# First attention with keys ready for two more batches, weights rounded in pieces, groups of 3 and 5 batches, first steps transposed straight from X, and products with V in pairs

**Profiler page.** How to read it: one execution, slowest core, us unless ns; L and a number is a source line. 1 busy time by engine, 2 the same in 40 slices (tenths; PEclk the granted TensorE clock), 3 DMA queues, 4 the chain that set the end, 5 groups by cost and what they waited for, 6 DMA issues and landing times. The chain is left out here.

```text
span 467.6 us, 12850 instructions
## 1 busy us (share of the span) xinstructions
PE 396.0 (85%) x4296; PEld 327.5 (70%) x4296; DVE 391.8 (84%) x916; ACT 314.2 (67%) x879; POOL 255.5 (55%) x197
## 2 busy tenths in 40 slices
PE   3965376697889999999999999999999999998854
PEld 1753254476778878787888878787778787877744
DVE  4878437898989898989898989899999999996654
ACT  2554242658777877878797979797778787877511
POOL 2420427858464747484848475757575757573110
PEclk9976567899999999999999999999999999999887
DMA  5420211011040101112020111310202020202000
GB/s 190 161 68 1 45 47 56 0 59 31 25 107 34 52 37 47 58 26 72 19 72 28 56 39 45 105 46 30 68 28 67 28 67 28 58 29 58 17 8 22
DMA packets 25993, 23.79 MB, mean 51 GB/s; under 512 B 9541, under 2 KB 18927, under 8 KB 25967
## 3 DMA queue, kind: packets, MB, share of 16 engines
q1 hardware_dynamic: 25967, 23.45, 16.7%
HBM read 4.92 MB, written 1.05 MB: 13 GB/s over the span
## 5 line engine op out<-in xcount | busy, mean ns | idle before, releaser
L920 ACT ACTIVATE probs<-banks,nbias,sc 128x128 f32<-128x128 f32 x256 | 113.9, 463 | 68.2 <-DVE nbias L1199 68.2
L488 POOL TENSOR_TENSOR rnorm<-ssf,minus_half 128x16 f32<-128x16 f32 x32 | 93.4, 2920 | 106.6 <-DVE ssf L1183 106.6
L480 POOL TENSOR_TENSOR qrot<-rot_c,rot_s 128x512 f32<-128x512 f32 x32 | 40.7, 1272 | 29.9 <-DVE rot_s L1167 29.9
L920 ACT ACTIVATION_READ_ACCUMULATOR probs<-banks,nbias,sc 128x1 f32 x256 | 53.6, 209 | 0.0
L626 PE MATMUL banks<-wqkv_hi,hT_hi 128*128 128x512 f32 (+1 forms) x96 | 43.7, 455 | 6.3 <-ACT squares L912 3.8
L1164 DVE TENSOR_TENSOR rot_c<-banks,rot_tab 128x512 f32<-128x512 f32 x64 | 43.7, 683 | 1.8 <-PE banks L626 1.7
L1167 DVE TENSOR_TENSOR rot_s<-banks,rot_tab 128x512 f32<-128x512 f32 x64 | 43.5, 679 | 0.0
L707 PE MATMUL banks<-ident,probs 128*128 128x128 f32 x256 | 37.4, 279 | 5.5 <-ACT probs L920 4.2
L1176 DVE TENSOR_REDUCE ss<-squares 128x16 f32<-128x1024 f32 x32 | 38.8, 1212 | 2.4 <-ACT squares L912 2.1
L480 POOL TENSOR_TENSOR krot<-rot_c,rot_s 128x512 f32<-128x512 f32 x32 | 40.7, 1272 | 0.0
L912 ACT ACTIVATE squares<-banks 128x512 f32<-128x512 f32 x64 | 38.0, 602 | 3.8 <-DVE rot_s L1167 3.8
(11 more groups left out here) (117 smaller groups left out, 1064.9 us busy)
## 6 DMA issues: line engine op xcount, KB each, us to landing
V<-V_next SPq DMA_DIRECT2D x32, 256.0 KB, 2.3
xs<-X SPq DMA_DIRECT2D x16, 128.0 KB, 2.0
Vmix<-V_next SPq DMA_DIRECT2D x16, 128.0 KB, 2.3
Vmix<-V SPq DMA_DIRECT2D x16, 128.0 KB, 2.3
wqkv_sb<-in_L_ffn_wqkv_dram SPq DMA_DIRECT2D x2, 768.0 KB, 9.0
X<-a_xn SPq DMA_DIRECT2D x8, 128.0 KB, 2.6
out_dram<-wqkv_sb SPq DMA_DIRECT2D x8, 128.0 KB, 1.8
x_parts<-x_parts SPq DMA_DIRECT2D x16, 56.0 KB, 2.1
```

Source lines behind the costliest of these rows:

```text
L480: nc.gpsimd.tensor_tensor((qrot, krot)[which][t][:, :], rot_c[t][:, which, :], rot_s[t][:, which, :], ALU.add).then_inc((s_qrot, s_krot)[w ...
L488: nc.gpsimd.tensor_tensor(rnorm[t][:, :], ssf[:, :], minus_half[:, :], ALU.pow).then_inc(s_rnorm[t], 1)
L920: last = nc.scalar.activation(probs[t][:, h, :], bank_s[:, half, P * (h % 4):P * (h % 4) + P], ACT.Exp, bias=nbias[t][:, h:h + 1], scale=s ...
```

**Starting point.**

| what | value |
|---|---|
| median of 3 runs (lowest to highest) | 470.43 us (469.56 to 472.78) |
| profiled execution, its span | 469.41 us, 467.6 us |
| busy share PE, DVE, ACT, POOL | 85%, 84%, 67%, 55% |
| 30 to 60 us: granted PE clock | 0.57 and 0.54 in the two halves |
| 140 to 400 us: granted PE clock | 1.00 |
| exponentials of batches 5 and 6 of the first attention start at | 38.66 and 44.34 us |
| shares of the first four batches on VectorE | from 30.08 to 36.24 us |
| copies of V0_next to V0, one per step: first and last of 16 start at | 68.2 and 415.3 us |

**Computes.**

```python
def attn(x):                                   # "first attention"
    xs = x[:, global_idx, :]                   # even tokens of each segment of 128
    qh = xs.reshape(b, n_seg, k, 16, 8)
    scores = einsum('bsqhd,bskhd->bshqk', qh, qh) / sqrt(8)
    seg_out = einsum('bshqk,bskhd->bsqhd', softmax(scores), qh)
    a_os = seg_out.reshape(b, n_seg * k, d)
    den = a_os.sum(-1)
    return scatter_add(a_os * (den / sums_at_idx)[:, None])   # sums_at_idx is den here

def layer(x, ...):                             # twice
    q, k, v = split(shift_token(x) @ wqkv, 3)
    q, k = rotary_xpos(l2norm(q) * qs, l2norm(k) * ksc)
    x = x + local_attention(q, k, v) @ wo      # softmax over a window of 64 + 64 keys
    h = layernorm(shift_token(x)) * lg + lb
    a, g = split(h @ w1 + b1, 2)
    return x + (a * gelu(g)) @ w2 + b2

x = layernorm(x + attn(x))
x = layernorm(x + ffn(x))                      # ffn: layer 0, then layer 1
```

**Modification.** The first attention gets two buffers for the transposed batch and for the grouped keys, so that TensorE transposes batch b+3 and VectorE prepares it before the values of batch b. The rounding of wqkv is cut into three pieces per layer; the first layer's pieces come after the outputs of batches 1 to 3, and the second layer's come behind the first steps of the loop, as does the remainder of w1. The groups are 3 and 5 batches instead of 4 and 4, and shares, statistics and norm of each stand elsewhere in VectorE's order. Steps 0 to 3 transpose X itself, with no copy to xs. In attend the products for the upper and lower 64 columns of every head follow each other for t=0 too, as before for t=1 alone; those of t=0 for the lower columns now take 128 rows instead of 64. In the diff, declarations of the two buffers and loops that merely take A_GROUPS in place of A_HALF are left out.

```diff
--- before.py
+++ after.py
...
@@ -290,6 +290,11 @@
         FULL = 3
+
+        def direct(n):
+
+            return isinstance(n, int) and n <= FULL
+
         LAST_NORM = DEPTH * BATCH - BATCH + 3
@@ -324,7 +329,7 @@
         WTS_DMAS = 4
-        A_HALF = BATCH // 2
+        A_GROUPS = ((0, 3), (3, BATCH))
         A_PIECES = ((0, 1), (1, 3), (3, BATCH))
@@ -344,7 +349,7 @@
             for l in range(DEPTH):
-                sp.dma_start(wqkv_sb[:, l, :, :], wqkv[l].rearrange("p (k n) -> p k n", k=3)).then_inc(s_wqkv, 16)
+                sp.dma_start(wqkv_sb[:, l, :, :], wqkv[l].rearrange("p (k n) -> p k n", k=3)).then_inc(s_wqkv[l], 16)
             sp.dma_start(wo_sb[:, :, :, :].rearrange("p l k n -> p (l k) n"),
@@ -358,14 +363,14 @@
 
-                part = slice(half * A_HALF, half * A_HALF + A_HALF)
+                part = slice(*A_GROUPS[half])
                 sp.wait_ge(s_axn, half + 1)
...
                 sp.wait_ge(s_ax_dma, 64 * half + 64)
-                sp.sem_inc(x_ready, A_HALF)
+                sp.sem_inc(x_ready, part.stop - part.start)
 
@@ -377,8 +382,8 @@
                     sp.wait_ge(x_ready, n + 1)
-                    if exists(n - 1):
-                        sp.wait_ge(s_hT_ps, n)
+                if exists(n) and not direct(n):
+                    sp.wait_ge(s_hT_ps, n)
                     sp.dma_start(xs[:, :, :], X[:, bass.ds(n, 1), :, :].rearrange("p o t d -> p (o t) d")
@@ -428,7 +433,8 @@
                 body(n, False)
-            place_stream(1)
+                if n == A_GROUPS[0][1] - 1:
+                    place_stream(1)
             switch = BATCH + 3
@@ -459,18 +465,21 @@
                         nc.gpsimd.tensor_tensor(to, table, scale, ALU.mult).then_inc(s_rot, 1)
-            for l in range(DEPTH):
-                pool.wait_ge(s_whi, l + 1)
-                nc.gpsimd.tensor_tensor(wqkv_lo[:, l, :, :], wqkv_sb[:, l, :, :], wqkv_hi[:, l, :, :].bitcast(F32),
-                                        ALU.subtract).then_inc(s_wlo, 1)
+            def rest_of_wqkv(l):
+                for which in range(3):
+                    pool.wait_ge(s_whi, 3 * l + which + 1)
+                    nc.gpsimd.tensor_tensor(wqkv_lo[:, l, which, :], wqkv_sb[:, l, which, :],
+                                            wqkv_hi[:, l, which, :].bitcast(F32), ALU.subtract).then_inc(s_wlo, 1)
+
+            rest_of_wqkv(0)
             pool.wait_ge(s_setup, 3)
...
             def a_power(half):
-                part = slice(half * A_HALF, half * A_HALF + A_HALF)
+                part = slice(*A_GROUPS[half])
                 pool.wait_ge(s_ave, half + 1)
...
                                         a_ve[:, part, :].rearrange("p b i -> p (b i)"),
-                                        minus_half[:, 0:2 * A_HALF], ALU.pow).then_inc(s_arstd, 1)
+                                        minus_half[:, 0:2 * (part.stop - part.start)], ALU.pow).then_inc(s_arstd, 1)
 
@@ -531,11 +540,12 @@
             body(0, False)
+            a_power(1)
+            body(1, False)
             for l, (hi, lo) in enumerate(((w1_hi, w1_lo), (w1_next_hi, w1_next_lo))):
...
                 nc.gpsimd.tensor_tensor(lo[:, :], w1_raw[:, l, :], hi[:, :].bitcast(F32), ALU.subtract).then_inc(s_w1_lo, 1)
-            body(1, False)
-            a_power(1)
+            rest_of_wqkv(1)
             walk(pool, body, 2)
@@ -557,8 +567,8 @@
                             bank_as[64 * s:64 * s + 64, g, :],
-                            a_xT[dims, 64 * s:64 * s + 64],
-                            a_xTg[dims, s, :, :].rearrange("p m j -> p (m j)"), start=True, stop=True)
+                            a_xT[b % 2][dims, 64 * s:64 * s + 64],
+                            a_xTg[b % 2][dims, s, :, :].rearrange("p m j -> p (m j)"), start=True, stop=True)
                 last.then_inc(s_as, 1)
@@ -592,24 +602,29 @@
             a_transpose(1)
+            a_transpose(2)
             for b in range(BATCH - 1):
                 a_scores(b + 1)
-                if b + 2 == A_PIECES[2][0]:
+                if b + 3 == A_PIECES[2][0]:
                     pe.wait_ge(s_ax[2], 16)
-                if b + 2 < BATCH:
-                    a_transpose(b + 2)
+                if b + 3 < BATCH:
+                    a_transpose(b + 3)
                 a_values(b)
...
             def transpose_h(n):
-                pe.wait_ge(s_xs, 16 * n + 16)
+                if direct(n):
+                    pe.wait_ge(x_ready, n + 1)
+                else:
+                    pe.wait_ge(s_xs, 16 * n - 16 * FULL)
                 if exists(n - 1):
...
                 for t in range(TILES):
-                    last = nc.tensor.transpose(bank_v[:, P * t:P * t + P], xs[:, t, :], ident[:, :])
+                    tokens = X[:, n, t, :] if direct(n) else xs[:, t, :]
+                    last = nc.tensor.transpose(bank_v[:, P * t:P * t + P], tokens, ident[:, :])
                 last.then_inc(s_hT_ps, 1)
@@ -721,16 +736,11 @@
                         cols = slice(DH * h, DH * h + DH)
-                        last = nc.tensor.matmul(bank_o[64:P, cols], probsT[:, SLOT[h], 64:P],
-                                                (V1 if t else V0)[:, cols], start=True, stop=True)
-                        if t == 1:
-                            last = nc.tensor.matmul(bank_o[0:64, cols], probsT[:, SLOT[h], 0:64], Vmix[:, cols],
-                                                    start=True, stop=True)
-                if t == 0:
-                    for h in range(HEADS):
-                        cols = slice(DH * h, DH * h + DH)
-                        last = nc.tensor.matmul(bank_o[0:64, cols], probsT[0:64, SLOT[h], 0:64], V0[0:64, cols],
-                                                start=True, stop=True)
+                        nc.tensor.matmul(bank_o[64:P, cols], probsT[:, SLOT[h], 64:P],
+                                         (V1 if t else V0)[:, cols], start=True, stop=True)
+
+                        last = nc.tensor.matmul(bank_o[0:64, cols], probsT[:, SLOT[h], 0:64],
+                                                (Vmix if t else V0)[:, cols], start=True, stop=True)
                 last.then_inc(s_o_ps[t], 1)
@@ -858,12 +868,13 @@
 
-            pe.wait_ge(s_wlo, DEPTH)
+            pe.wait_ge(s_wlo, 3)
             pe.wait_ge(s_bf, 2)
...
             pe.wait_ge(s_w1_lo, DEPTH)
+            pe.wait_ge(s_wlo, 3 * DEPTH)
             walk(pe, body, FULL)
@@ -888,18 +899,18 @@
 
-            def round_wqkv(l):
-                act.wait_ge(s_wqkv, 16 * DEPTH)
-                nc.scalar.activation(wqkv_hi[:, l, :, :], wqkv_sb[:, l, :, :], ACT.Copy).then_inc(s_whi, 1)
+            def round_wqkv(l, which):
+                act.wait_ge(s_wqkv[l], 16)
+                nc.scalar.activation(wqkv_hi[:, l, which, :], wqkv_sb[:, l, which, :], ACT.Copy).then_inc(s_whi, 1)
 
...
                     a_exps(b + 1)
-                if b in (3, 5):
-                    round_wqkv((b - 3) // 2)
                 a_output(b)
+                if 1 <= b <= 3:
+                    round_wqkv(0, b - 1)
 
@@ -1023,12 +1034,15 @@
             body(-1, False)
+            body(0, False)
             act.wait_ge(s_w1, 16 * DEPTH)
...
                 nc.scalar.activation(hi[:, :], w1_raw[:, l, :], ACT.Copy).then_inc(s_w1_hi, 1)
-            walk(act, body, 0)
+            for which in range(3):
+                round_wqkv(1, which)
+            walk(act, body, 1)
 
@@ -1036,13 +1050,13 @@
                 dve.wait_ge(s_axT_ps, b + 1)
-                if exists(b - 1):
-                    dve.wait_ge(s_as, b)
-                nc.vector.tensor_copy(a_xT[:, :], bank_q[:, 0:P]).then_inc(s_axT, 1)
+                if exists(b - 2):
+                    dve.wait_ge(s_as, b - 1)
+                nc.vector.tensor_copy(a_xT[b % 2][:, :], bank_q[:, 0:P]).then_inc(s_axT, 1)
 
...
                     last = nc.vector.tensor_tensor(
-                        a_xTg[:, s, :, :],
+                        a_xTg[b % 2][:, s, :, :],
                         bank_q[:, 64 * s:64 * s + 64].unsqueeze(1).broadcast_to([P, 4, A_KEYS]),
@@ -1072,13 +1086,13 @@
             def a_shares(half):
-                part = slice(half * A_HALF, half * A_HALF + A_HALF)
-                n = half + 1
-                dve.wait_ge(s_ao9, n * A_HALF)
+                part = slice(*A_GROUPS[half])
+                n, size = half + 1, A_GROUPS[half][1] - A_GROUPS[half][0]
+                dve.wait_ge(s_ao9, A_GROUPS[half][1])
                 nc.vector.reciprocal(a_rec[:, part, :].unsqueeze(3), a_o9[:, part, :, A_DH:A_DH + 1]).then_inc(s_arec, 1)
...
                 nc.vector.tensor_tensor(a_o[:, part, :, :], a_o9[:, part, :, 0:A_DH],
-                                        a_rec[:, part, :].unsqueeze(3).broadcast_to([P, A_HALF, A_HEADS, A_DH]),
+                                        a_rec[:, part, :].unsqueeze(3).broadcast_to([P, size, A_HEADS, A_DH]),
                                         ALU.mult).then_inc(s_ao, 1)
```

(38 more changed lines are left out.)

**Effect.** The kernel now needs 1.2% more time.

The changed kernel takes 476.94 us in the median (475.07 to 477.95), the kernel before 471.21 us beside it: a ratio of 1.0117, with a 95% interval from 1.0065 to 1.017. So it is slower by 5.7 us, where 454 us had been forecast. The profiled execution has a span of 475.9 us, against 467.6 us before.

What follows compares the result with a forecast made beforehand. PE was taken to limit the loop's first layer, VectorE (96.54 us busy per 100) the second. From 470.4 us, 8 us came off for the first attention and 8 for the loop, giving 454 us, range 445 to 464.

Steps and rivals of the forecast that it cites:

- First attention: First attention before the loop: batches 4 to 7 take 19 us instead of 29, about 10 sooner; net 8 us.
- GpSimd's remainders fall into the ramp: Start of the loop: GpSimd's moved weight remainder lands there, counted among what is given back from the first attention's 10 us.
- Pairs at t=0 run side by side: Products with V in attend(t=0), every loop step: pairing upper and lower columns hides nearly 1.1 us of PE per step.
- PE limits the first layer: Loop: PE limiting makes pairing worth about 0.9 us for 8 first-layer steps, perhaps 0.1 us in the second; sum 8 us.
- The way to the other side: Rival: VectorE sets the step in both layers, pairing frees nothing, ramp delays exceed the saving; 476 us; slower given 0.04.
- the ring: First attention: VectorE, TensorE and ScalarE pass each batch round in turn; 5.7 us per round without the wait for GpSimd.

**Why the prediction was wrong.**

The main cause, stated outright: the products with V of t=0 in pairs free 1.06 us of TensorE per step at a place where TensorE already waited for VectorE. The freed time became idle time (0.58 us before, 1.74 us after), and behind that idle time TensorE's granted clock fell from 1.00 to 0.50 for some 3.5 us, in 12 of 13 steps. A step, as the mean of two in the first layer, grew from 22.68 to 24.08 us. With the products' old order put back and all else of the change kept, the kernel took 463.80 us instead of 476.94: the pairing costs 13.1 us (14.3 us when each kernel is set against the runs of the kernel before beside it). In the kernel before, the pairs alone cost 11.0 us (483.40 against 472.41).

It is the clock, and not the longer wait itself, that costs the time. In the one step of the changed kernel behind whose wait of 1.74 us the clock stayed at 1.00 the time was 23.13 us (305.99 to 329.12); the same step of the kernel with the old order of the products took 23.29 us (296.72 to 320.01).

- *First attention: 10 us sooner, 2 us given back, net 8.* Right in the net, and in the way: the second layer's weight remainder no longer stands ahead of the power on GpSimd, and VectorE's wait of 6.75 us for it is gone. The exponentials of batches 4 and 7 are 14.3 us apart instead of 29.0, against 19 forecast: the shares aren't between them any more, and the three rounds took 5.55, 4.79 and 3.93 us instead of 5.7 each. As batch 4 itself starts 3.6 us later, the loop's first transposes come 11.2 us sooner. The shares of five batches cost 4.2 us on VectorE ahead of the first rotation (52.67 to 56.90 us), as estimated, and the first rotation comes 8.6 us sooner. Without the pairing the kernel is 8.6 us faster than before (472.41 to 463.80; by the interval 6.6 to 11.0). The two traces show less, 5.2 us (spans of 467.6 and 462.4 us): the profiled execution of the kernel before, at 469.41 us, lies 3.0 us under that median.
- *GpSimd's remainders fall into the ramp, the first steps of the loop.* Right, and one place shows it, in the kernel without the pairing. Its timeline:

```profile
99.26 3.79 POOL L471 TENSOR_TENSOR wqkv_lo<-wqkv_sb,wqkv_hi 128x512 fp32r<-128x512 f32 x3
...
113.47 0.69 PE L777 MATMUL banks<-ident,h2n 128*128 128x128 f32 x2 [2.81 <-DVE h2n L1291]
```

  GpSimd works 3.79 us on the second layer's remainder ahead of a step's rotations, and PE then waits 2.81 us for a norm whose power comes from GpSimd; the granted clock is at 0.50 there, from 113 to 119 us. The lead over the kernel before goes from 9.0 us (119.10 against 110.06 for the transposes of o_sb) to 5.7 us (133.19 against 127.54) there. That the remainder causes it was read from the trace, not tried.
- *Pairs at t=0 run side by side, as at t=1, and free nearly 1.1 us of PE.* Right: 2.14 us became 1.08. The two products of a pair start within 0.01 us of each other. The reason given, 71 ns for each record in the line of the upper columns' products (36.6 us for 512), doesn't show it, since the unpaired lower columns of t=0 took as much (1.14 us for 16 records). What shows it in the kernel before are the pairs of t=1, whose 32 records start within 0.93 us (172.94 to 173.87). (The Trainium skill, page TensorEngine Tiling (Array Packing), section Key Properties, says that different tiles of the array can load weights and multiply in parallel; the trace agrees, with those 2.14 and 1.08 us.)
- *PE limits the first layer, so 0.9 us per step come off.* This is the step that failed. It took a busy share of 96.27% for the limit. What ends the part of the step that holds the pairs is a chain: from the projection with wo of t=1 over VectorE's sum, the shifting DMA, statistics, the row maximum and o_sb to TensorE's transposes, 8.22 us before (180.37 to 188.59) and 8.31 us after (177.82 to 186.13). The products with V of t=0 lie beside this chain, not in it. The timeline of the kernel before showed it with 0.58 us of idle time, ended by VectorE, at the first instruction behind them that needs VectorE. Such a wait says that nothing TensorE does between the start of that chain and the wait is limiting, even at 96% busy. So the pairing frees nothing there, where 0.9 us per step had been forecast.
- *What the forecast did not hold at all: the clock.* The part of the step behind the wait went from 12.61 to 13.95 us, with the same work in it; the projection with wo there takes 1.94 us instead of 1.15. With unread products put in the freed time the clock stayed at 1.00 from 200 to 300 us, the step went back to 22.68 us, and the kernel took 466.97 us, 10 us less than without them. That also rules out that the pairs' own load lowers the clock. The runs show no length of idle time that decides it: 1.74 us was followed by the lower clock or not, and in the kernel before a wait of 2.66 us (up to 109.16 us) was not. (The Trainium skill, page TensorE: Matmul & The Clock Gate, section Part 1: The HAM clock gate, says that the array's clock is halved after idle time; the trace agrees with a granted clock of 0.50 behind 12 of the 13 waits, and shows one behind which it stayed at 1.00.)
- *The way to the other side* was VectorE setting the step, so that pairing frees nothing, and a ramp that loses more than the ring saves, with 476 us. The first half is right, the second is not: the ramp kept its gain, and it was the clock that lost it. That the number is near the measured one is chance.

What stays open: why one wait of 1.74 us leaves the clock alone, and what a pairing would be worth if PE's idle time could be filled with the step's own work. Making o_sb before the row maximum didn't do it (478.96 us), because the idle time moved to h2n, the next thing that PE needs from VectorE, and stayed at 1.66 us. Another way was not tried: in the chain that ends the wait, VectorE's nbias (128x8, the row maxima made ready for the exponentials) takes 0.88 us at 184.59 and ends as GpSimd ends krot, the rotated keys (184.19 to 185.45); at 171.85 it takes 0.18 us. So part of the wait may be VectorE held up by GpSimd; this is read from the trace alone.

**What to carry to other kernels.**

Before shortening work on the busiest engine, go forward from that work to the first wait on the engine and look at who ends it: if another engine does, with a chain that doesn't hold that work, the freed time only lengthens the wait, even at 96% busy. On TensorE such a wait can cost more than nothing, so compare the granted clock in windows of a microsecond behind it, before and after. And time the parts of a bundle apart: here one gain of 8.6 us hid behind one loss of 13 to 14 us.

**What was not expected of the hardware.**

An idle time of 1.74 us in a step of 24 us, on an engine that is busy over 90% of the time, was followed by half the clock for some 3.5 us, in step after step; 0.58 us at the same place was not, and once neither was 1.74 us. And unread products worth 18.3 us of PE made the kernel 10 us faster (476.94 to 466.97).
